# A four-layer convolution kernel: the shifted halves for the second convolutions go through transfers on SyncE's queue

## The chip, the cores and the metric

The program runs on all 8 cores of one Trainium2 chip. Each core works alone on one image of a batch of 8 (32 channels of 128 x 128, float32); no data passes between cores. The metric is the device time in microseconds (us) of the slowest core. Engines: TensorE (PE; its weight loads are shown apart as PEld), VectorE (DVE), ScalarE (ACT), GpSimd (POOL), SyncE (SP, which issues transfers and here does nothing else), and 16 DMA engines that carry the transfers. A turn below is one pass of a loop over the eight chunks of an image.

## What is computed

Four layers follow one another, each as `x = x + layer(_gn(x))`, where `_gn` with 32 groups of one channel each is a normalization of every channel over its image. Layer 0 is untouched by the change: its 1x1 and depthwise convolutions and its products in the frequency domain run before 150 us of the trace. The other three, cut to what matters here:

```python
# layer 1
dct_feat = gelu(conv3x3(x, conv_w, conv_b))
out = gelu(conv3x3(dct_feat, ddct_w, ddct_b)) + dct_feat
out_0 = resize(block_iddct(conv2d(out, dct_w, dct_b, stride=8, padding=2, dilation=2, groups=c)))
wgt = sigmoid(conv1x1(relu(conv3x3(x, w1_w, w1_b)), w3_w, w3_b))
return conv3x3(out_0 * wgt, after_w, after_b)
# layer 2
edge = resize(haar_edge(x))                      # (3a - b - c - d) / 2 over 2x2 blocks
h = bn(conv3x3(x, w1, b1)); h = where(h > 0, h, a_prelu * h)
return x + bn(conv3x3(h, w2, b2)) + edge
# layer 3
out = relu(bn(conv3x3(x, w1_eff)))               # w_eff: ten experts summed with alpha
return relu(bn(conv3x3(out, w2_eff)) + x)
```

## The kernel before

**Layout.** An image lies on 128 partitions as four interleaved row groups of 32 channels: partition 32r + c holds rows r, r+4, r+8 and so on of channel c, so 32 rows of 128 elements each. Eight chunks of four such rows are the unit of work (`CH = 8`, `QC = 4`); a chunk's result of 128 x 512 elements fills one PSUM bank.

**A 3x3 convolution** (`conv3x3`, line 603) is, for each chunk, 3 column offsets times 4 row groups, 12 calls that each give 32 output partitions (the trace shows two matmuls for each, 24 a chunk). Output rows of groups 1 and 2 find all their neighbours in one stack of rows. Groups 0 and 3 need a neighbour from the row before or after, and read a second buffer, the *shifted* one: its partitions 0 to 63 are a plain copy of the aligned buffer's, its partitions 64 to 127 a copy moved down by one row. Every convolution's input is therefore kept as a pair (aligned, shifted).

**Who writes the pairs.** A layer's normalized input (`nin`) is written by three engines at once: ACT the aligned buffer, POOL the lower half of the shifted one, DVE its upper half. The input of the second convolution of a stage (`feat` in layer 1's first stage, `hid` in the others) is written once, aligned, by one engine, and then copied: POOL's `lower` (line 1407) copies partitions 0 to 63 and DVE's `upper` (line 1067) partitions 64 to 127, a chunk at a time. For `feat` the same copies stand at lines 1491 and 1236. Each raises `hid_l` or `hid_u`, and TensorE's `wait_hid(s, n)` waits until the lower halves of chunks up to n + 1 and the upper halves up to n are there.

The four stages with such copies, in the order of the program:

- **Stage 0** (layer 1): `conv` at sampled columns (line 618), ACT's gelu to `feat` (line 943), copies, then the two `ddct` groups e = 0 and 1 (line 714, four chunks each), ACT's gelu of them (line 952), and then the eight chunks of `w1` (line 603), the first of which waits for the gelu of group e = 0.
- **Stage 1** (layer 1): TensorE does `w3` chunk by chunk (line 741), ACT its sigmoid (line 962). DVE's turn for chunk n: two interpolation steps (lines 1271, 1273), the product into `hid` (line 1277), a wait for that product, `upper(1, n)`. POOL copies beside it. Then the `after` convolution on TensorE and, only when DVE has ended its eight turns, its additions and statistics (lines 1283, 1071) for each chunk.
- **Stage 2** (layer 2): convolution `l2a`. DVE's turn: two Haar steps (line 1309), two steps of the PReLU (lines 1314, 1316), a wait, `upper(2, n)`. After `l2a`, TensorE makes four edge groups (line 774); group 2 waits for DVE's seventh Haar step and group 3 for the eighth. They come ahead of the convolution `l2b` in TensorE's order. DVE takes `l2b`'s results after it has handled the edge terms (lines 1321 to 1340, 1349), with POOL adding beside it (line 1518).
- **Stage 3** (layer 3): convolution `l3a`, ACT's relu to `hid` (line 985), copies, convolution `l3b`, DVE's last steps (lines 1373, 1375), stores.

Between layers a group normalization (DVE line 1041, TensorE line 432, POOL line 1391, DVE line 1052) lets nothing pass: it needs the statistics of the last chunk, and the next layer's normalization needs its result.

SyncE's program before: all loads from HBM, the last two of them (late constants, experts) once layer 0's products are done; then, from line 411 on, it only waits for the final chunks and stores them. The order of every engine's work is written out by hand.

Of the kernel before, what the change touches and what calls it, by code (L numbers as in the profile page):

```python
# [11 lines left out]
P = 128  # L12
# [5 lines left out]
CH = 8  # L18
QC = NQ // CH
# [91 lines left out]

GNB = 4
TABLE_BANKS = (5, 6, 7, 4)

RAW_PARTS = (0, CH // 4), (CH // 4, CH // 2), (CH // 2, 3 * CH // 4), (3 * CH // 4, CH - 1), (CH - 1, CH)

# [6 lines left out]
def build(nc, bands_in, rows_in, data_in, const_in, late_data_in, late_const_in, ktoep_in, qtoep_in, vtab_in, experts_in, out):  # L123
    ctx = ExitStack()
    with ctx:
# [3 lines left out]
        def sem(name):  # L129
            return ctx.enter_context(nc.semaphore(name))  # L130
# [66 lines left out]
        nin, hid = pair(0), pair(PAIR)  # L197

        WF = PHASES * (NI + 1)
        feat = tuple(region(PAIR + NQ * WP * n, (NQ + n) * WF).rearrange("p (q d i) -> p q d i", d=PHASES, i=NI + 1) for n in range(2))  # L200
# [35 lines left out]
        def by_pixel(bank):  # L236
# [39 lines left out]
        pads, nin_a, nin_l, nin_u = sem("pads"), sem("nin_a"), sem("nin_l"), sem("nin_u")  # L276
# [2 lines left out]
        dct_full, dct_ev, up_full, hor_ev, dif_ready, w3_full, gate_ev, interp, gated_a, after_full = (  # L279
            sem(n) for n in ("dct_full", "dct_ev", "up_full", "hor_ev", "dif_ready", "w3_full", "gate_ev",  # L280
                             "interp", "gated_a", "after_full"))
        hid_l, hid_u, hid_edge, hid_pads, x_half, x_upd = (sem(n) for n in ("hid_l", "hid_u", "hid_edge", "hid_pads", "x_half", "x_upd"))
        l2a_full, haar_ready, l2_h, l2_neg, prelu_a, edge_full, etmp_ev, etmp_pad, x_scale, x_nin, edge_near, x_pre, l2b_full = (
            sem(n) for n in ("l2a_full", "haar_ready", "l2_h", "l2_neg", "prelu_a", "edge_full", "etmp_ev", "etmp_pad",
                             "x_scale", "x_nin", "edge_near", "x_pre", "l2b_full"))
# [14 lines left out]
        def chunk(ap, n):  # L300

            return ap[:, QC * n:QC * (n + 1), :]

        def inner(ap, n, shift=0, p0=0, p1=P):

            return ap[p0:p1, QC * n + shift:QC * (n + 1) + shift, LEFT:LEFT + W]
# [77 lines left out]
        @block.sync  # L384
        def _(sp):

            for (n0, n1), land in zip(RAW_PARTS, raw_land):
                sp.dma_start(xs[:, BANK * n0:BANK * n1], bands_in[:, HALO * W + BANK * n0:HALO * W + BANK * n1]).then_inc(land, 16)
            sp.dma_start(const[:, :], const_in).then_inc(const_land, 16)
            sp.dma_start(xs_top, bands_in[:, 0:HALO * W]).then_inc(raw_above, 16)  # L390

            at = N_BASIS + N_QTOEP // 2
            sp.dma_start(region(0, at), qtoep_in[:, 0:at]).then_inc(qtoep_land, 16)
            sp.dma_start(data[:, :], data_in).then_inc(data_land, 16)
            sp.dma_start(region(at, N_QTOEP // 2), qtoep_in[:, at:]).then_inc(qtoep_rest, 16)
            sp.dma_start(xs[:, GR * W:], bands_in[:, (HALO + GR) * W:]).then_inc(raw_below, 16)
            sp.dma_start(region(kt_at, N_KTOEP), ktoep_in).then_inc(ktoep_land, 16)
            for h, m in enumerate(MKV):
                sp.dma_start(tvv[0:m, h].rearrange("p c m -> p (c m)"), vtab_in[sum(MKV[:h]):sum(MKV[:h + 1])]).then_inc(vtab_land, 16)
            sp.dma_start(late[:, :], late_data_in).then_inc(late_land, 16)  # L400

            sp.wait_ge(kvs_dve, 2)
            sp.wait_ge(qs_pool, 2)
            sp.wait_ge(kvs_act, 5)
            sp.dma_start(xs[:, 0:PIX], rows_in).then_inc(x_land, 16)

            sp.wait_ge(kv_full, 4 * STEPS)
            sp.dma_start(region(LATE, N_LATE_CONST), late_const_in).then_inc(late_land, 16)
            sp.dma_start(raw.rearrange("p e n -> p (e n)"), experts_in).then_inc(exp_land, 16)

            for n0, n1 in STORES:
                sp.wait_ge(x_upd, 2 * CH + n1)
                sp.dma_start(out[:, BANK * n0:BANK * n1], xs[:, BANK * n0:BANK * n1]).then_inc(stored, 16)
            sp.wait_ge(x_upd, 3 * CH + 1)
            sp.dma_start(half_of_last(out, 1), half_of_last(xs, 1)).then_inc(stored, 16)
            sp.wait_ge(stored, 16 * (len(STORES) + 1))
            sp.wait_ge(pool_stored, 16)

        @block.tensor
        def _(pe):  # L420
# [213 lines left out]

            def wait_hid(s, n):

                pe.wait_ge(hid_l, CH * s + min(n + 2, CH))
                pe.wait_ge(hid_u, CH * s + n + 1)

            pe.wait_ge(tk_zero, 1)  # L640
            keep_warm(GNB, 6)
# [64 lines left out]
            for e in range(2):  # L706
                wait_hid(0, 4 * e + 3)

                for t in range(TAPS):
                    for dx in range(3):  # L710
                        for r in (0, 2):
                            for s in range(2):
                                q0 = 8 * (2 * e + s)
# [279 lines left out]
        def _(dve):  # L993
# [68 lines left out]
                    nc.vector.tensor_scalar(nin[1][64:P, q0 + 1:q1 + 1, LEFT:LEFT + W], xq[64:P, q0:q1, :], rstd[64:P, :],  # L1062
                                            nmr[64:P, :], ALU.mult, ALU.add).then_inc(nin_u, 1)

            def upper(s, n):

                nc.vector.tensor_copy(inner(hid[1], n, 1, 64, P), inner(hid[0], n, 0, 64, P)).then_inc(hid_u, 1)  # L1067

            def stats_of(n):

                nc.vector.bn_stats(stats[:, n, :], flat(n)).then_inc(gn_chunk, 1)
# [161 lines left out]
            normalize_upper(1)  # L1233
            for n in range(CH):
                dve.wait_ge(gelu_a, n + 1)
                nc.vector.tensor_copy(feat[1][64:P, QC * n + 1:QC * (n + 1) + 1], feat[0][64:P, QC * n:QC * (n + 1)]).then_inc(hid_u, 1)
                if n == 0:
                    dve.wait_ge(exp_land, 16)
                sum_experts(n)
# [10 lines left out]
            for n in range(CH):  # L1250
                dve.wait_ge(w1_full, n + 1)
                if n == 0:
                    dve.wait_ge(samp_ready, 1)
                    dve.wait_ge(hid_l, CH)
                nc.vector.tensor_scalar(inner(hid[0], n), as_rows(ps[:, n, :]), d("w1_b"), 0.0, ALU.add, ALU.max
                                        ).then_inc(relu_ev, 1)
                if n < EXPERTS - CH:
                    sum_experts(CH + n)
                elif n < EXPERTS - CH + 2:
                    band_experts(n - (EXPERTS - CH))  # L1260
                if n == 4:
                    dve.wait_ge(dct_full, 1)
                    for h in range(2):
                        last = nc.vector.tensor_tensor(dtv[:, h, :], ps[:, 0, h * P:(h + 1) * P], d("dct_b"), ALU.add)
                    last.then_inc(dct_ev, 1)
            dve.wait_ge(hor_ev, 4)
            dve.wait_ge(dif_ready, 1)
            for n in range(CH):
                rows = ring_a[:, n % 2, :].rearrange("p (i a w) -> p i a w", a=2, w=W)
                i0 = 2 * n  # L1270
                nc.vector.scalar_tensor_tensor(rows[:, :, 0, :], dif[:, i0:i0 + 2, :], k("even"), horv[:, i0:i0 + 2, :],  # L1271
                                               ALU.mult, ALU.add)
                nc.vector.scalar_tensor_tensor(rows[:, :, 1, :], dif[:, i0 + 1:i0 + 3, :], k("odd"), horv[:, i0:i0 + 2, :],
                                               ALU.mult, ALU.add).then_inc(interp, 1)
                dve.wait_ge(interp, n + 1)
                dve.wait_ge(gate_ev, n + 1)
                nc.vector.tensor_tensor(inner(hid[0], n), as_rows(ring_a[:, n % 2, :]), as_rows(ring_b[:, n % 2, :]),  # L1277
                                        ALU.mult).then_inc(gated_a, 1)
                dve.wait_ge(gated_a, n + 1)
                upper(1, n)  # L1280
            for n in range(CH - 1):
                dve.wait_ge(after_full, n + 1)
                nc.vector.scalar_tensor_tensor(flat(n), ps[:, n, :], d("after_b"), flat(n), ALU.add, ALU.add).then_inc(x_upd, 1)
# [18 lines left out]
            for n in range(CH):  # L1302
# [4 lines left out]
                for to, src in zip(haar, nin):  # L1307
                    q0, q1 = QC * n, QC * (n + 1) if n < CH - 1 else to.shape[1]
# [6 lines left out]
                dve.wait_ge(l2_neg, n + 1)  # L1315
                nc.vector.scalar_tensor_tensor(inner(hid[0], n), as_rows(h), 0.0, as_rows(neg), ALU.max, ALU.add  # L1316
                                               ).then_inc(prelu_a, 1)
                dve.wait_ge(prelu_a, n + 1)
                upper(2, n)
            dve.wait_ge(etmp_ev, 4)  # L1320
            nc.vector.tensor_copy(etmp[:, :, 0:1], etmp[:, :, 1:2])
            nc.vector.tensor_copy(etmp[:, :, ETW - 1:ETW], etmp[:, :, ETW - 2:ETW - 1]).then_inc(etmp_pad, 1)
# [34 lines left out]
            group_norm(3)  # L1357
            normalize_upper(3)
            nc.vector.tensor_tensor(skip_bias, nmr, bn_t[:, 3:4], ALU.add).then_inc(l3_bias, 1)
            for n in range(CH):  # L1360
                dve.wait_ge(l3_a, n + 1)
                upper(3, n)

            for n in range(CH + 1):
                if n < CH - 1:
                    bank, part, x = ps[:, n, :], skip[:, BANK * n:BANK * (n + 1)], flat(n)
# [12 lines left out]
        def _(pool):  # L1379
# [13 lines left out]
            def normalize_lower(l):  # L1393
# [5 lines left out]
                for step in range(CH + 1):  # L1399
# [1 line left out]
                    q0, q1 = q0 + (step > 0), min(q1 + 1, NQ)  # L1401
                    nc.gpsimd.tensor_scalar(nin[1][0:64, q0:q1, LEFT:LEFT + W], xq[0:64, q0:q1, :], rstd[0:64, :],  # L1402
                                            nmr[0:64, :], ALU.mult, ALU.add).then_inc(nin_l, 1)

            def lower(s, n):

                nc.gpsimd.tensor_copy(inner(hid[1], n, 0, 0, 64), inner(hid[0], n, 0, 0, 64)).then_inc(hid_l, 1)  # L1407

            def cut_q(half):

# [75 lines left out]
            nc.gpsimd.memset(region(at, SAMP), 0.0).then_inc(pads, 1)  # L1486
            rstd_of(1)
            normalize_lower(1)
            for n in range(CH):
                pool.wait_ge(gelu_a, n + 1)  # L1490
                nc.gpsimd.tensor_copy(feat[1][0:64, QC * n:QC * (n + 1)], feat[0][0:64, QC * n:QC * (n + 1)]).then_inc(hid_l, 1)

            pool.wait_ge(ddct_full, 2)
            pool.wait_ge(samp_add, 1)
            for buf in hid:
# [5 lines left out]
            pool.wait_ge(hid_pads, 1)  # L1501
            pool.wait_ge(hor_ev, 4)
            nc.gpsimd.tensor_tensor(dif[:, 1:NI, :], horv[:, 1:NI, :], horv[:, 0:NI - 1, :], ALU.subtract).then_inc(dif_ready, 1)
            for n in range(CH):
                pool.wait_ge(gated_a, n + 1)
                lower(1, n)

            rstd_of(2)
            normalize_lower(2)
            for n in range(CH):  # L1510
                pool.wait_ge(prelu_a, n + 1)
                lower(2, n)
            for n in range(CH):
                e = etmp[:, QC * n:QC * (n + 1), :]
                pool.wait_ge(edge_near, n + 1)
# [4 lines left out]

            rstd_of(3)
            normalize_lower(3)
            for n in range(CH):
                pool.wait_ge(l3_a, n + 1)
                lower(3, n)
            pool.wait_ge(x_upd, 3 * CH)
            nc.gpsimd.dma_start(half_of_last(out, 0), half_of_last(xs, 0)).then_inc(pool_stored, 16)

# [194 lines left out]
```

## Time and profile before

| | |
|---|---|
| device time, median of 3 runs | 341.15 us (340.86 to 341.5) |
| the profiled execution: its own time | 342.38 us |
| its span on the slowest core (core 7) | 340.4 us |
| spans of the 8 cores | 336.1 to 340.4 us |
| busy, share of the span | PE 92%, DVE 66%, ACT 46%, POOL 37% |
| DMA share of 16 engines, hardware queue of SP | 13.8% |

The span runs from the first to the last instruction of a core; the execution's own time is 1.98 us longer. TensorE is nearly always busy, but the share says nothing on which gaps set the end; the chain of work that ended last does. PE's busy time also grows when its clock is low, so the granted clock (1.00 is full speed, 2.4 GHz; 0.50 is 1.2 GHz) is read beside it. In the rows, "L603 PE ... x24" is 24 instructions of line 603, and "[0.40 <-ACT arena L952]" means that the engine sat idle 0.40 us before this and was released by that instruction.

### The profile page before, as it was taken

Reading aid. Unit: us, or ns where it says so; the run is one execution under the profiler, and the core shown is the slowest. Engines: PE = TensorE matmul, PEld = TensorE weight load, DVE = VectorE, ACT = ScalarE, POOL = GpSimd, SP = SyncE. Lnnn points to the kernel's source line nnn. Section 1 sums busy time; section 2 is a strip of 40 time slices with the busy share of each in tenths; the row PEclk is TensorE's granted clock in tenths of the full one; section 3 lists DMA queues with packets and bytes.
Section 4 is the critical chain, followed back from the end, with each engine's and each line's share of the span. In section 5 each row is a group of like instructions: output and inputs, shape, how many; then the busy total and the mean of one; then the engine's idle time right before and its main releaser. Section 6 shows DMA issues by size and latency. Waiting matters only on the chain.

```text
span 340.4 us, 8449 instructions; the slowest of 8 cores (336.1 to 340.4 us)
## 1 busy us (share of the span) xinstructions
PE 314.0 (92%) x3638; PEld 197.9 (58%) x3638; DVE 224.7 (66%) x432; ACT 158.1 (46%) x279; POOL 124.7 (37%) x165
## 2 busy tenths in 40 slices
PE   8499999988989997789999999997997799999996
PEld 3399999975978986467773333244432234533343
DVE  2731525078988648968536618998999897871455
ACT  1345279697749777349342043200865200386200
POOL 1340255035403335949320043320833475473100
PEclk9789999999999999979999999999999699999999
DMA  7999000006000004100000000000000000000033
GB/s 200 304 258 232 7 2 4 0 2 248 1 2 2 2 4 131 34 0 5 2 4 2 0 2 0 1 2 0 2 2 0 2 0 3 0 2 2 2 123 125
DMA packets 3270, 14.57 MB, mean 43 GB/s; under 512 B 382, under 2 KB 894, under 8 KB 2590
## 3 DMA queue, kind: packets, MB, share of 16 engines
q1 hardware_dynamic: 3186, 13.91, 13.8%
q8 instruction: 29, 0.48, 0.6%
q0 software_dynamic: 48, 0.13, 0.1%
q14 instruction: 7, 0.06, 0.1%
HBM read 11.94 MB, written 2.10 MB: 41 GB/s over the span
## 4 chain that ended last, share of the span: by engine, by line
PE 58%; DVE 24%; ACT 8%; issue 4%; DMA 3%; POOL 1%; SPq 1%; DVEq 0%; POOLq 0%
PE ps L603 25%; PE ps L482 8%; PE ps L618 6%; PE ps L523 5%; ACT arena L837 4%; DMA arena<-q_toeplitz 3%; DVE arena L1309 3%; DVE arena L1062 3%; DVE arena L1113 2%; PE ps L490 2%; PE ps L459 2%; PE ps L445 2%; DVE arena L1277 2%; DVE arena L1271 1%; DVE arena L1316 1%
## 5 line engine op out<-in xcount | busy, mean ns | idle before, releaser
L603 PE MATMUL ps<-arena,late 128*32 128x512 f32 (+3 forms) x840 | 86.4, 568 | 0.5 <-ACT arena L952 0.4
L603 PEld LDWEIGHTS ps<-arena,late 128*32 128x32 f32 x840 | 32.7, 110 | 52.5 <-issue 49.8
L1088 DVE TENSOR_TENSOR arena<-ps,arena 64x256 f32<-64x256 f32 x64 | 27.0, 423 | 28.2 <-ACT arena L837 27.7
L603 PE MATMUL ps<-arena,l3w 128*32 128x512 f32 (+3 forms) x432 | 41.7, 546 | 0.3 <-DVE arena L1062 0.3
L824 ACT ACTIVATE arena<-ps 112x512 f32<-112x512 f32 (+2 forms) x56 | 31.9, 595 | 19.2 <-PE ps L482 9.6
L819 ACT ACTIVATE arena<-xs,small 128x512 f32<-128x512 f32 (+2 forms) x27 | 18.1, 755 | 45.0 <-DVE small L1052 45.0
L482 PE MATMUL ps<-data,arena 128*112 128x128 f32 (+1 forms) x320 | 36.3, 274 | 0.2 <-DVE arena L1151 0.2
L482 PEld LDWEIGHTS ps<-data,arena 128*112 128x112 f32 (+1 forms) x320 | 35.2, 172 | 1.7 <-issue 1.6
L1407 POOL COPY arena<-arena 64x512 f32<-64x512 f32 x24 | 20.6, 860 | 38.2 <-DVE arena L1316 15.8
L523 PE MATMUL ps<-arena,tk 112*64 112x128 f32 (+3 forms) x320 | 31.6, 253 | 2.0 <-ACT arena L842 1.9
L603 PEld LDWEIGHTS ps<-arena,l3w 128*32 128x32 f32 x432 | 17.9, 108 | 24.4 <-issue 23.3
L837 ACT ACTIVATE arena<-ps 32x512 f32<-32x512 f32 (+1 forms) x48 | 28.2, 588 | 8.3 <-PE ps L523 7.3
L523 PE MATMUL ps<-arena,tv 112*64 112x128 f32 (+3 forms) x320 | 31.7, 253 | 0.0
L523 PEld LDWEIGHTS ps<-arena,tk 112*64 112x64 f32 (+1 forms) x320 | 28.7, 136 | 4.6 <-issue 2.3
L1431 POOL TENSOR_TENSOR arena<-arena,data 128x256 f32<-128x256 f32 x16 | 11.7, 729 | 49.1 <-ACT arena L842 49.1
L523 PEld LDWEIGHTS ps<-arena,tv 112*64 112x64 f32 (+1 forms) x320 | 28.7, 136 | 0.0
L1402 POOL TENSOR_SCALAR arena<-xs,small 64x512 f32<-64x512 f32 (+2 forms) x27 | 22.8, 853 | 0.9 <-DVE small L1052 0.9
L1062 DVE TENSOR_SCALAR arena<-xs,small 64x512 f32<-64x512 f32 (+2 forms) x27 | 21.4, 863 | 0.1
L618 PE MATMUL ps<-arena,late 128*32 128x192 f32 (+4 forms) x432 | 20.5, 352 | 0.3 <-DVE arena L1062 0.3
L618 PEld LDWEIGHTS ps<-arena,late 128*32 128x32 f32 x432 | 15.4, 111 | 5.8 <-issue 1.1
L1067 DVE COPY arena<-arena 64x512 f32<-64x512 f32 x24 | 10.6, 441 | 12.3 <-ACT arena L985 11.7
L424 PE MATMUL ps<-tk 128*128 128x512 f32 x30 | 17.1, 703 | 1.5 <-DVE tk L1153 1.5
(140 smaller groups left out, 484.7 us busy)
## 6 DMA issues: line engine op xcount, KB each, us to landing
xs<-x_rows SPq DMA_DIRECT2D x1, 2048.0 KB, 8.0
arena<-k_toeplitz SPq DMA_DIRECT2D x1, 1568.0 KB, 17.5
xs<-x_bands SPq DMA_DIRECT2D x3, 512.0 KB, 6.5
out<-xs SPq DMA_DIRECT2D x3, 512.0 KB, 2.8
late<-late_weights SPq DMA_DIRECT2D x1, 1376.0 KB, 26.9
tv<-v_table SPq DMA_DIRECT2D x1, 896.0 KB
arena<-experts SPq DMA_DIRECT2D x1, 720.0 KB, 6.9
tv<-v_table SPq DMA_DIRECT2D x1, 672.0 KB
```

The lines of the kernel that those rows point to most:

```text
L424: nc.tensor.matmul(ps[:, bank, :], rows[:, 0:P], rows[:, 0:BANK], start=True, stop=True)
L482: last = nc.tensor.matmul(ps[0:m, job % WINDOW_BANKS, :].rearrange("p (c j g) -> p c j g", j=WJ, g=BLK)[:, :, j, :], kvs[:, WJ * wg + j, y ...
L523: last = nc.tensor.matmul(ps[NF * v:NF * (v + 1), b, c:BANK:nch], t[0:MKV[h], h, ch0 + c, :], kvt[0:MKV[h], s0:s1 + 1:s1 - s0, v, ch0 - CC ...
L603: last = nc.tensor.matmul(ps[C * r:C * (r + 1), n if bank is None else bank, W * q.start:W * q.stop], w[:, r, dx, :], buf[:, q0 + q.start: ...
L618: last = nc.tensor.matmul(o, w[:, r, dx, :], eighths(buf[:, q0 + q.start:q0 + q.stop, x0:x0 + W])[:, :, :, s0:s1], start=(dx == 0), stop=( ...
L819: nc.scalar.activation(nin[0][:, q0:q1, LEFT:LEFT + W], xq[:, q0:q1, :], ACT.Identity, bias=nmr, scale=rstd).then_inc(nin_a, 1)
L824: nc.scalar.activation(to, bank, ACT.Copy).then_inc(win_ev, 1)
L837: last = nc.scalar.activation(spec[to:to + p1 - p0, :, sub, ch0:ch0 + nch], bank[p0:p1], ACT.Copy)
L1062: nc.vector.tensor_scalar(nin[1][64:P, q0 + 1:q1 + 1, LEFT:LEFT + W], xq[64:P, q0:q1, :], rstd[64:P, :], nmr[64:P, :], ALU.mult, ALU.add). ...
L1088: last = nc.vector.tensor_tensor(part, bank[NF * s:NF * (s + 1)], part, ALU.mult)
L1402: nc.gpsimd.tensor_scalar(nin[1][0:64, q0:q1, LEFT:LEFT + W], xq[0:64, q0:q1, :], rstd[0:64, :], nmr[0:64, :], ALU.mult, ALU.add).then_inc ...
L1407: nc.gpsimd.tensor_copy(inner(hid[1], n, 0, 0, 64), inner(hid[0], n, 0, 0, 64)).then_inc(hid_l, 1)
```

## The change

Stages 0 to 3 no longer copy on DVE and POOL. SyncE issues, for each chunk, two transfers from SBUF to SBUF, one for each half of the partitions, as soon as the aligned chunk is written. A transfer on `hid` moves 64 partitions x 4 rows x 132 elements (the rows' pad columns included), which is 2112 bytes a partition; one on `feat` moves 1904 bytes a partition. Each raises one of four semaphores by 16, taken in turn by chunk, and SyncE waits for chunk n - 4 to have landed before it issues chunk n. TensorE waits for both transfers of chunk n + 1. DVE's `upper`, POOL's `lower`, and the two copies on `feat` are gone. SyncE's new work stands between the load of the experts and the final stores.

```diff
+HID_SEMS = 4
+        hid_land = [sem("hid_land%d" % n) for n in range(HID_SEMS)]
+        def shifted_copy(stage, n):
+            return hid_land[n % HID_SEMS], 32 * (CH // HID_SEMS * stage + n // HID_SEMS + 1)
@@ block.sync, after the load of the experts
+            def shift_rows(stage, bufs, ready):
+                for n in range(CH):
+                    land, done = shifted_copy(stage, n)
+                    if done > 32:
+                        sp.wait_ge(land, done - 32)
+                    sp.wait_ge(ready, n + 1)
+                    aligned, shifted = (b.rearrange("p q a b -> p q (a b)") if stage == 0 else b for b in bufs)
+                    q0, q1 = QC * n, QC * (n + 1)
+                    sp.dma_start(shifted[0:64, q0:q1], aligned[0:64, q0:q1]).then_inc(land, 16)
+                    sp.dma_start(shifted[64:P, q0 + 1:q1 + 1], aligned[64:P, q0:q1]).then_inc(land, 16)
+
+            sp.wait_ge(pads, 1)
+            shift_rows(0, feat, gelu_a)
+            sp.wait_ge(hid_pads, 1)
+            shift_rows(1, hid, gated_a)
+            shift_rows(2, hid, prelu_a)
+            shift_rows(3, hid, l3_a)
@@ block.tensor
             def wait_hid(s, n):
-                pe.wait_ge(hid_l, CH * s + min(n + 2, CH))
-                pe.wait_ge(hid_u, CH * s + n + 1)
+                for m in range(max(n - HID_SEMS + 2, 0), min(n + 2, CH)) if s == 0 else range(n, min(n + 2, CH)):
+                    pe.wait_ge(*shifted_copy(s, m))
@@ block.vector
-            def upper(s, n):
-                nc.vector.tensor_copy(inner(hid[1], n, 1, 64, P), inner(hid[0], n, 0, 64, P)).then_inc(hid_u, 1)
-                nc.vector.tensor_copy(feat[1][64:P, QC * n + 1:QC * (n + 1) + 1], feat[0][64:P, QC * n:QC * (n + 1)]).then_inc(hid_u, 1)
-                    dve.wait_ge(hid_l, CH)
+                    for m in range(CH - HID_SEMS, CH):
+                        dve.wait_ge(*shifted_copy(0, m))
-                dve.wait_ge(gated_a, n + 1)
-                upper(1, n)
-                dve.wait_ge(prelu_a, n + 1)
-                upper(2, n)
-            for n in range(CH):
-                dve.wait_ge(l3_a, n + 1)
-                upper(3, n)
@@ block.gpsimd
-            def lower(s, n):
-                nc.gpsimd.tensor_copy(inner(hid[1], n, 0, 0, 64), inner(hid[0], n, 0, 0, 64)).then_inc(hid_l, 1)
-                pool.wait_ge(gelu_a, n + 1)
-                nc.gpsimd.tensor_copy(feat[1][0:64, QC * n:QC * (n + 1)], feat[0][0:64, QC * n:QC * (n + 1)]).then_inc(hid_l, 1)
...
```

The lines left out remove POOL's three loops over `lower(1, n)`, `lower(2, n)` and `lower(3, n)` with their waits for `gated_a`, `prelu_a` and `l3_a`.

## Rows read from the trace of the kernel before

**Rows 1.** Spans and mean granted clock of the cores.
```profile
core 1: 339.9 us, clock 0.974
...
core 7: 340.4 us, clock 0.975
```

**Rows 2.** Chain that ended last, core 7: start us, us, what.
```profile
236.00 0.41 DVE small L1041
...
266.64 1.93 PE ps L774 x4
268.57 22.85 PE ps L603 x214
...
292.42 0.41 DVE small L1041
...
295.56 41.73 PE ps L603 x409
```

**Rows 3.** Timeline, stage 0: start us, us, engine, line, instructions [idle before].
```profile
174.20 4.17 PE L714 MATMUL ps<-arena,late 128*32 128x128 f32 x144
174.45 0.79 ACT L943 ACTIVATE arena<-ps,data 128x256 f32<-128x256 f32 x2 [1.73 <-PE ps L618]
...
178.77 13.13 PE L603 MATMUL ps<-arena,late 128*32 128x512 f32 x120 [0.40 <-ACT arena L952]
```

**Rows 4.** Timeline, stage 1: DVE's first turns, PE, and DVE's first addition.
```profile
205.84 0.48 DVE L1271 SCALAR_TENSOR_TENSOR arena<-arena 128x256 f32<-128x256 f32 x1
...
206.99 0.69 DVE L1277 TENSOR_TENSOR arena<-arena 128x512 f32<-128x512 f32 x1 [0.28 <-ACT arena L962]
...
207.72 0.42 DVE L1067 COPY arena<-arena 64x512 f32<-64x512 f32 x1
207.75 0.86 POOL L1407 COPY arena<-arena 64x512 f32<-64x512 f32 x1 [2.87 <-DVE arena L1277]
...
208.18 0.72 DVE L1271 SCALAR_TENSOR_TENSOR arena<-arena 128x256 f32<-128x256 f32 x1
...
210.51 0.72 DVE L1271 SCALAR_TENSOR_TENSOR arena<-arena 128x256 f32<-128x256 f32 x1
...
212.13 21.03 PE L603 MATMUL ps<-arena,late 128*32 128x512 f32 x216
...
224.52 0.75 DVE L1283 SCALAR_TENSOR_TENSOR xs<-ps,data,xs 128x512 f32<-128x512 f32 x1
```

**Rows 5.** Timeline, stage 2: first turn up to its copy, edge groups.
```profile
245.76 0.87 DVE L1309 SCALAR_TENSOR_TENSOR arena<-arena 128x256 f32<-128x256 f32 x2
...
247.78 0.42 DVE L1067 COPY arena<-arena 64x512 f32<-64x512 f32 x1
...
259.70 1.94 PE L774 MATMUL ps<-arena 128*32 128x64 f32 x18
...
263.84 1.07 PE L774 MATMUL ps<-arena 128*32 128x512 f32 x8 [2.20 <-DVE arena L1309]
```

**Rows 6.** A stretch of core 7: us, PE, PEld, DVE, ACT, POOL busy, clock, DMA.
```profile
268.00:270.00 2.00, 2.00 (x14) 0.61 (x10) 0.77 (x5) 0.60 (x1) 0.55 (x1) 0.50 0.00 0
```

**Rows 7.** Chains: first two rows core 2, last two core 1.
```profile
266.54 20.71 PE ps L603 x216
...
288.25 0.41 DVE small L1041
...
236.99 0.41 DVE small L1041
...
292.03 0.41 DVE small L1041
```

**Rows 8.** DMA issues: KB each, median us to landing; the last SP issue.
```profile
out<-xs SPq DMA_DIRECT2D x3, 512.0 KB, 2.8
...
out<-xs SPq DMA_DIRECT2D x1, 128.0 KB, 1.7
...
338.29 0.33 SPq L415 DMA_DIRECT2D out<-xs  x1
```

More of the change, by code:

```diff
@@ L281, in build @@
                              "interp", "gated_a", "after_full"))
-        hid_l, hid_u, hid_edge, hid_pads, x_half, x_upd = (sem(n) for n in ("hid_l", "hid_u", "hid_edge", "hid_pads", "x_half", "x_upd"))
+        hid_edge, hid_pads, x_half, x_upd = (sem(n) for n in ("hid_edge", "hid_pads", "x_half", "x_upd"))
+        hid_land = [sem("hid_land%d" % n) for n in range(HID_SEMS)]
         l2a_full, haar_ready, l2_h, l2_neg, prelu_a, edge_full, etmp_ev, etmp_pad, x_scale, x_nin, edge_near, x_pre, l2b_full = (
@@ L1488, in _ @@
             normalize_lower(1)
-            for n in range(CH):
-                pool.wait_ge(gelu_a, n + 1)
-                nc.gpsimd.tensor_copy(feat[1][0:64, QC * n:QC * (n + 1)], feat[0][0:64, QC * n:QC * (n + 1)]).then_inc(hid_l, 1)
             pool.wait_ge(ddct_full, 2)
@@ L1503, in _ @@
             nc.gpsimd.tensor_tensor(dif[:, 1:NI, :], horv[:, 1:NI, :], horv[:, 0:NI - 1, :], ALU.subtract).then_inc(dif_ready, 1)
-            for n in range(CH):
-                pool.wait_ge(gated_a, n + 1)
-                lower(1, n)
             rstd_of(2)
             normalize_lower(2)
-            for n in range(CH):
-                pool.wait_ge(prelu_a, n + 1)
-                lower(2, n)
             for n in range(CH):
@@ L1522, in _ @@
             normalize_lower(3)
-            for n in range(CH):
-                pool.wait_ge(l3_a, n + 1)
-                lower(3, n)
             pool.wait_ge(x_upd, 3 * CH)
```

## The prediction

> **What bounds the kernel now.** I read the cores first, then the chain that ended last, then the timeline of each stage that has the copies, then the clock by stretches, and last the transfers. The slowest core is core 7 with a span of 340.4 us, the next is core 1 with 339.9 [rows 1]. The chain is nearly all TensorE from 295.56 us to the end (stage 3) [rows 2], so nothing that only frees DVE or POOL helps there. Two of its stretches are not TensorE. The first ends at DVE's statistics at 236.00 [rows 2]: DVE is in its turns with the product and the copy until 224.52 and only then takes the results of the `after` convolution, of which TensorE has made chunks since 212.13 [rows 4]. The second is stage 2: TensorE waits 2.20 us for DVE's seventh Haar step [rows 5], a second time for the eighth until 266.64, and starts `l2b` at 268.57 [rows 2]. In that stretch the granted clock falls to 0.50, 1.2 GHz [rows 6]: the eight chunks of `l2b` take 22.85 us on core 7 [rows 2], and 20.71 on core 2 [rows 7], which kept its clock. So the copies matter through DVE in stages 1 and 2, and through the landing time where TensorE waits for a copy at once, in stage 0.
>
> **The landing time L**, from the end of the aligned write to the moment when the second transfer of a chunk has landed. No transfer inside SBUF is in the trace. The nearest rows are stores to HBM: 128 KB (a transfer on `hid` has 132 KB) land 1.7 us after issue, and the issue occupies SP 0.33 us [rows 8]. The second transfer is issued some 0.4 us after the first, so L = 0.05 + 0.4 + 1.7 = 2.15; I take 2.2. From below, 1.7 (second issue hidden, and SBUF may answer sooner than HBM). From above, 2.8 for the landing of 512 KB [rows 8] plus 0.45 gives 3.3, and since here 64 partitions feed each transfer, and a run may be as short as one row, I keep 3.7 as the far end. I choose near the lower end because in size the 128 KB row is the nearest by far.
>
> The Trainium skill ("DMA: Bandwidth & Descriptors", Rules for kernel authors) speaks against such a pair: two transfers to disjoint partition halves serialize, and one of 128 partitions should be used. With that page's fixed cost of about 2.0 us plus bytes over 436 GB/s (section on the anatomy of one DMA, fitted to GpSimd's path), my estimate from the page is 2.3 us each and some 3.1 us for the pair with the two issues; by it stage 0 would cost 0.9 us and stage 1 another 0.3 us more than below, and the time would be 335.3 us. The same page calls HBM the slowest target for the write's receipt, which speaks for less here; no row shows either.
>
> **Stage 0, a loss.** Gelu of chunk 7 ends at 174.45 + 0.79 = 175.24. The two `ddct` groups take 4.17 us together; the second ends at 178.77 - 0.40 = 178.37 and so starts at about 176.3 [rows 3]. It needs chunk 7's halves: after the change at 175.24 + 2.2 = 177.44, 1.1 us late. Of that, 0.40 us is given back, since `w1` waited that long for ACT already [rows 3]. What is queued behind the wait on TensorE is `ddct` 1, all of `w1` and `w3`, without a later gap, so +0.75 us for everything after. With L = 1.7 it is +0.25, with 3.7 +2.25. TensorE's idle time of 1.1 us follows 20 us of work, and I count no clock loss for it.
>
> **Stage 1, a gain at the tail.** A turn of DVE takes 210.51 - 208.18 = 2.33 us. The copy and the wait ahead of it are 208.18 - (206.99 + 0.69) = 0.50 us. With POOL's copy from 207.75 beside it the first interpolation step takes 0.72 us, without it, in the first turn, 0.48 [rows 4]: another 0.24. The new turn is 1.59 us, and the eighth product ends at 207.68 + 7 x 1.59 = 218.8 in place of 224. DVE then starts its additions 5.7 us earlier, but it catches up with TensorE, whose chunks come each 2.63 us (21.03 / 8) until 233.16 [rows 4]. From there the tail is that of stage 2 on core 2: `l2b` ends at 287.25, the aggregate starts at 288.25, 1.00 us later [rows 7]. So 234.2 in place of 236.00 [rows 2]: -1.8 us. The transfers must be in time: chunk 1 is written at 207.68 + 1.59 = 209.3 and TensorE wants it at 212.13 [rows 4], which covers L up to 2.8; each later chunk has 1.0 us more. With L = 3.7, 0.9 us of this gain is lost.
>
> **Stage 2, the main gain.** Two removals act on DVE's turn at once. Up to the copy its first turn, with POOL idle, takes 247.78 - 245.76 = 2.02 us [rows 5], and that is what every turn becomes. The eighth Haar step then ends at 245.76 + 7 x 2.02 + 0.9 = 260.8. What is late next? TensorE: `l2a` ends at 259.70, edge groups 0 and 1 take 1.94 us, so 261.64, and group 2 takes 1.07 [rows 5], so 262.7; the eighth step is already there, group 3 runs another 1.1 us, and `l2b` starts at 263.8 without a gap, in place of 268.57. Without a gap there is no fall of the clock: from the start of `l2b` to the statistics' aggregate it takes 288.25 - 266.54 = 21.7 us as on core 2 [rows 7], in place of 23.85 on core 7 [rows 2]. The aggregate starts at 285.5 in place of 292.42: -6.9 us, of which 4.8 from the earlier start and 2.1 from the clock. DVE's edge work keeps its distance from the start of `l2b`, as it hangs on ACT's eviction of edge group 3. Should DVE be slowed by the transfers as it was by POOL, its turns would be some 0.3 us longer, the eighth step would come at 263.0 and cost 0.3 us. Landing is no matter here: chunk 1 is written 14 us before `l2b` starts, chunk 7 some 17 us before it is wanted.
>
> **Stage 3 and the rest, nothing.** TensorE runs `l3a` and `l3b` back to back, 41.73 us [rows 2]; `l3b` finds chunks 0 to 2 long landed, and chunk 7, written at about 317.3, is wanted six chunks (15.7 us) later: that is the cover, and it would hold up to L = 14. SP's 64 issues of 0.33 to 0.45 us are 0.9 us a chunk at most against turns of 1.59 and more. Its final stores stand behind all of them in order, but the last shift is issued before 320 and the first store waits for `x_upd` beyond 322. POOL's lighter program ends ahead of each layer's normalization as before.
>
> **Sum.** On core 7: +0.75 - 1.8 - 6.9 = -7.95, to 332.45. The slowest core counts. Core 1 has its first aggregate at 236.99, a microsecond after core 7, and the second at 292.03 [rows 7], 55.04 us later; the new distance is 285.5 - 236.0 = 49.5 for any core, so it gains 5.54 + 1.05 = 6.6: 339.9 - 6.6 = 333.3. It becomes the slowest, and the span shrinks by 340.4 - 333.3 = 7.1 us. Against the profiled execution's own 342.38 that is 335.3. That execution is 1.23 us above the median of the runs shown, 341.15; I take the difference off the median: 334.05, say 334.1 us.
>
> **Rivals.**
> 1. *The landing is long but bounded* (L = 3.7). For it: half the partitions for each transfer, two in flight. Against: the 128 KB row. +1.5 in stage 0 and +0.9 in stage 1: 336.5 us. Chance 0.13.
> 2. *The clock stays low somewhere.* TensorE has a new gap in stage 0, and what makes a clock fall differs between cores (core 2 had its gaps in stage 2 too and kept it). If the slowest core still loses what core 1 lost, about 1.7 us, 335.8 us. Chance 0.10.
> 3. *The transfers cannot keep the pace: slower than before.* If a chunk's pair takes p us on the queue and not 0.4 to 0.9, the eighth chunk of stage 1 lands at 207.68 + 8p + 1.4 and TensorE wants it at 212.13 + 6 x 2.63 = 227.9: it is late by 8p - 18.8 us, nothing up to p = 2.35. That passes the whole gain of 7.1 at p = 3.25; stage 0, whose last chunk has no such cover, brings the point lower, to about 2.6 by my estimate. For it: the rows moved are pieces of a buffer, and if each run of a row goes by itself there are four or more to a partition. Against: 512 KB in 2.8 us against 128 KB in 1.7 [rows 8] is 0.4 us for each 128 KB more. The Trainium skill (same page, Specifications) puts full rate at 512 bytes and more; a `feat` run alone has 476. At p = 3.5 stage 1 alone gives 334.1 + 9.2 = 343.3 us. Chance 0.05.
> 4. *DVE's turns don't shrink*, because ACT's ring buffers set them: then only stage 0 is left, 341.9 us. Against: in both loops DVE shows hardly an idle gap, and ACT is released by DVE. Chance 0.03.
>
> **Numbers.** My forecast holds 0.69. The range reaches from L = 1.7 with core 7's full gain (332.6) past rivals 1 and 2 and part of their sum: 332.3 to 337.6. What a measurement here can tell from no change is 0.2%, 0.7 us. Faster: 0.69 + 0.13 + 0.10 + 0.01 = 0.93; slower 0.05 and half of rival 4: 0.06; within 0.2%: 0.01.
>
> **What would show it.** In the profile after: DVE turns of about 1.6 us in stage 1 and 2.0 in stage 2; edge group 3 without a gap and `l2b` about 20.7 us long at full clock; DVE's last statistics of stage 1 waiting for TensorE; a gap of about 1.1 us in front of the second `ddct` group that waits for DMA; landings near 1.7 us after issue. I would be wrong if landing is over 3 us, if short runs make thousands of small packets, if turns stay near 2.3 and 2.8 us, or if the clock falls elsewhere.

## The result, and the profile after

The changed kernel takes 335.6 us (median of 4 runs, 334.93 to 336.01) against 341.32 us before (4 runs, 340.86 to 341.93) in the same measurement: ratio 0.9829, 95% interval 0.9809 to 0.9849, so 5.7 us faster. On a second chip it was 334.94 us (5 runs) against 341.68: 0.9806, interval 0.9779 to 0.9833, 6.7 us. 334.1 had been forecast, 1.5 us less. The profiled execution took 335.39 us. One execution of r5 and one of r10 below, 379.35 and 354.26 us, in which cores of one die ran at a clock of 0.82 to 0.90, are left out of the times.

Spans and clock of the cores; these answer to [rows 1]. In this execution all eight have the same mean clock, and from 160 us on the granted clock is 1.00 on every core.

```profile
core 1: 333.6 us, clock 0.985
...
core 6: 332.0 us, clock 0.985
core 7: 333.1 us, clock 0.985
```

The chain that ended last, core 1 (start us, us, what), answers to [rows 2, 7]. `conv3x3` is now line 630, `w3` 768, the edge groups 801, the aggregate 1068. From the landing at 179 us on the chain is TensorE but for the normalizations: DVE's loops have left it, and a transfer stands in it.

```profile
176.10 0.46 SPq L428
...
176.60 2.31 DMA arena<-arena
179.04 2.18 PE ps L741 x64
181.22 13.00 PE ps L630 x116
...
207.43 7.09 PE ps L768 x16
...
214.62 20.97 PE ps L630 x204
...
236.60 0.41 DVE small L1068
...
260.47 3.38 PE ps L801 x24
263.86 20.80 PE ps L630 x212
...
285.66 0.41 DVE small L1068
```

The timeline of stage 0 answers to [rows 3]. TensorE waits 1.86 us ahead of the second `ddct` group, and what it waits for is the second transfer of chunk 7: gelu ends at 176.03, the two issues take SP 0.46 and 0.58 us, and `ddct` starts at 179.04, 3.0 us after the write.

```profile
175.24 0.79 ACT L970 ACTIVATE arena<-ps,data 128x256 f32<-128x256 f32 x2 [1.75 <-PE ps L645]
...
176.60 0.58 SPq L429 DMA_DIRECT2D arena<-arena  x1
...
179.04 2.18 PE L741 MATMUL ps<-arena,late 128*32 128x128 f32 x72 [1.86 <-DMA arena<-arena]
```

Stage 1 and stage 2 answer to [rows 4, 5]. DVE's turn is 211.44 - 209.92 = 1.52 us in stage 1 and 252.11 - 250.19 = 1.92 us in stage 2, where it was 2.33 and 2.7 to 2.9; the first step of a turn of stage 1 now takes 0.48 us in every turn. DVE waits for TensorE in its additions (the row of 230.40), where before it was behind.

```profile
209.92 0.48 DVE L1294 SCALAR_TENSOR_TENSOR arena<-arena 128x256 f32<-128x256 f32 x1
...
211.44 0.48 DVE L1294 SCALAR_TENSOR_TENSOR arena<-arena 128x256 f32<-128x256 f32 x1
...
230.40 0.75 DVE L1304 SCALAR_TENSOR_TENSOR xs<-ps,data,xs 128x512 f32<-128x512 f32 x1 [1.12 <-PE ps L630]
...
250.19 0.88 DVE L1330 SCALAR_TENSOR_TENSOR arena<-arena 128x256 f32<-128x256 f32 x2
...
252.11 0.88 DVE L1330 SCALAR_TENSOR_TENSOR arena<-arena 128x256 f32<-128x256 f32 x2
```

Where the time went is read best from stretches between marks of the program, worked out from the starts in each timeline: (A) first `ddct` group to `w1`, (B) `w3` to the `after` convolution, (C) that to the aggregate, (D) aggregate to the edge groups, which is `l2a`, (E) edge groups to `l2b`, (F) `l2b` to the next aggregate. All in us; of the experiments the slowest core is shown.

| kernel, core | A | B | C | D | E | F |
|---|---|---|---|---|---|---|
| before, core 7 | 4.57 | 7.09 | 23.87 | 23.70 | 8.62 | 24.10 |
| before, core 1 | 4.61 | 7.09 | 23.85 | 23.64 | 8.56 | 22.84 |
| before, core 2 | 4.57 | 7.09 | 23.88 | 25.13 | 5.88 | 21.92 |
| changed, core 1 | 6.04 | 7.26 | 21.98 | 23.65 | 3.47 | 21.94 |
| r2, stage 0 on engines | 4.58 | 7.33 | 22.00 | 23.67 | 3.46 | 21.90 |
| r3, only stage 2 | 4.59 | 7.09 | 23.87 | 25.13 | 3.44 | 21.92 |
| r4, before with warm gaps | 4.60 | 7.09 | 23.88 | 23.68 | 7.31 | 22.16 |
| r5, POOL keeps lower | 6.09 | 7.09 | 21.99 | 23.67 | 4.10 | 22.05 |
| r6, DVE keeps upper | 6.09 | 7.29 | 22.01 | 23.70 | 6.02 | 22.02 |
| r7, chunk 7 on engines | 4.61 | 7.24 | 22.00 | 23.69 | 3.47 | 21.89 |
| r8, chunk 1 too | 4.60 | 7.09 | 22.07 | 23.70 | 3.46 | 21.89 |
| r10, only stage 1 | 4.65 | 7.33 | 21.99 | 23.64 | 8.62 | 23.65 |

On core 1 the change gives A +1.43, B +0.17, C -1.87, D 0, E -5.09, F -0.90, in all -6.3 us, which is its span's 339.9 - 333.6. On the other cores of the changed kernel each stretch lies within 0.1 us of core 1's.

### The profile page after: what moved, and what is told of

Read it like the earlier page. It is cut to its first block, busy times and chain, and to the rows that moved or that the text cites. A ratio compares the mean times of both kernels' runs of the same rounds, so it can differ in the third digit from the quotient of the medians.

```text
span 333.6 us, 8486 instructions; the slowest of 8 cores (332.0 to 333.6 us)
## 1 busy us (share of the span) xinstructions
PE 311.4 (93%) x3638; PEld 199.9 (60%) x3638; DVE 204.1 (61%) x400; ACT 158.1 (47%) x279; POOL 97.4 (29%) x133
## 3 DMA queue, kind: packets, MB, share of 16 engines
q1 hardware_dynamic: 8306, 22.35, 25.1%
## 4 chain that ended last, share of the span: by engine, by line
PE 73%; DVE 9%; ACT 7%; DMA 4%; issue 2%; POOL 2%; SPq 1%; POOLq 0%
PE ps L630 38%; PE ps L509 9%; PE ps L645 6%; PE ps L550 5%; ACT arena L864 4%; DMA arena<-q_toeplitz 3%; DVE arena L1136 2%; PE ps L768 2%; PE ps L517 2%; PE ps L486 2%; PE ps L472 2%; ACT arena L869 1%; PE ps L568 1%; PE ps L619 1%; DVE small L1121 1%
## 5 line engine op out<-in xcount | busy, mean ns | idle before, releaser
L630 PE MATMUL ps<-arena,late 128*32 128x512 f32 (+3 forms) x840 | 84.2, 556 | 0.2
L630 PEld LDWEIGHTS ps<-arena,l3w 128*32 128x32 f32 x432 | 19.4, 108 | 22.9 <-issue 22.3
L1388 DVE SCALAR_TENSOR_TENSOR arena<-ps,small,arena 128x512 f32<-128x512 f32 (+1 forms) x9 | 6.2, 691 | 23.8 <-PE ps L630 23.8
L1519 POOL TENSOR_TENSOR xs<-xs,arena 128x256 f32<-128x256 f32 x16 | 12.3, 792 | 23.1 <-DVE xs L1350 23.1
```

The source lines that it names most:

```text
L630: last = nc.tensor.matmul(ps[C * r:C * (r + 1), n if bank is None else bank, W * q.start:W * q.stop], w[:, r, dx, :], buf[:, q0 + q.start: ...
L1519: last = nc.gpsimd.tensor_tensor(x, x, e[:, :, 2 * par:2 * par + W // 2], ALU.add)
```

## The experiments

The theory: a loss in stage 0 by the landing of its last chunk, a gain in the tail of stage 1, and the main gain in stage 2, where DVE's turns and through them TensorE's gaps and clock were the limit. In the kernels r2, r3, r5 to r8 and r10 each half has its own semaphores, and two lists say in which stages it goes by a transfer; the rest is copied as before the change.

**r1, the changed kernel again.**

> The changed kernel once more, as the reference point for the others on this chip. Both theories: 335.4 to 335.9 us, 5.4 to 6.0 us under the kernel before. In the slowest core: 1.8 us of waiting in front of the second ddct group, DVE turns of 1.52 us in stage 1 and 1.92 in stage 2, no gap in front of edge group 3.

334.94 us (334.27 to 335.74), ratio to before 0.9806, 0.5 us below the range that I expected. It is the reference on this chip for r2 to r4, whose kernel before took 341.68 us.

**r2, stage 0 back on the engines.**

```diff
+LOWER_DMA = (1, 2, 3)
+UPPER_DMA = (1, 2, 3)
```

> Stage 0's copies go back to DVE and POOL, stages 1 to 3 stay on the transfers. Theory: the landing of chunk 7 delays everything behind the second ddct group one for one, so this is 1.5 to 1.7 us faster than the changed kernel: 333.9 to 334.2 us. Rival: the delay of stage 0 is absorbed by a later wait, or DVE and POOL are needed free in stage 0; then the time stays within 0.5 us of the changed kernel's, 335.2 to 336.0 us.

333.93 us (333.69 to 334.02), ratio 0.9772 (0.9748 to 0.9797), 1.0 us under r1, with no run of one inside the range of the other. A falls from 6.04 to 4.58 us, by the 1.5 us expected. The median gains less than the 1.5 to 1.7 us expected: B is up to 0.3 us longer (7.21 to 7.55 us over the cores, for a reason that stays open), and the slowest core of the traced execution reached its first `ddct` group at 174.95 us, 0.5 us later than the slowest cores of r1 (0 and 3): its clock was 0.57 and 0.92 in the stretches 10 to 20 and 20 to 30 us, against 0.66 to 0.68 and 0.98 to 1.00 there. That lies in layer 0, which no kernel here changes. The rival falls: nothing later absorbs stage 0's loss.

**r3, only stage 2 on transfers.**

```diff
+LOWER_DMA = (2,)
+UPPER_DMA = (2,)
```

> Only stage 2 uses the transfers; stages 0, 1 and 3 copy on DVE and POOL as before. Theory: stage 2 holds the main gain (earlier edge groups and the clock), 5.5 us of it; stage 1's 1.9 us and stage 0's loss are both missing: 335.5 to 336.2 us. Rival: the gain is spread over the stages with the number of copies that left DVE and POOL; then a quarter to a third of 5.7 us is seen, 339.4 to 339.9 us.

336.06 us, 5.6 us under before (ratio 0.9840, 0.9813 to 0.9867): the main gain sits in stage 2. The time lies in the range that I expected, but I had not expected that D is 25.13 us here and not 23.65. With the tail of stage 1 unchanged TensorE waits for the aggregate as long as before, and the clock falls at the start of `l2a`. The chain of core 1 and the clock there (stretch, busy PE, PEld, DVE, ACT, POOL, clock, DMA):

```profile
239.67 21.68 PE ps L646 x216
261.35 3.45 PE ps L823 x24
264.81 20.71 PE ps L646 x216
```

```profile
238.00:240.00 2.00, 2.00 (x11) 0.48 (x13) 1.96 (x5) 1.81 (x4) 1.74 (x3) 0.50 0.00 0
240.00:242.00 2.00, 2.00 (x36) 1.25 (x31) 2.00 (x3) 2.00 (x3) 2.00 (x3) 0.65 0.03 8
```

Before the change cores 0, 2 and 3 had that loss too (D of 25.1), and it was free, because DVE set the pace of stage 2 anyway. These are the cores that kept their clock in `l2b`: as `l2a` ended later there, TensorE waited only 0.2 to 0.3 us for the seventh Haar step, where the others waited 1.7 to 2.2 us. Core 2 before the change:

```profile
262.67 1.07 PE L774 MATMUL ps<-arena 128*32 128x512 f32 x8 [0.30 <-DVE arena L1309]
```

Once DVE is fast, a loss in `l2a` is paid in full, and six of the eight cores of r3 pay it.

**r4, the kernel before with the gaps filled.** Two idle matmuls (the trace shows each as two) ahead of edge group 2 and one ahead of group 3, their results unused:

```diff
                 pe.wait_ge(l2_h, e + 1)
+                if e == 2:
+                    pe.wait_ge(l2_h, GNB + 2)
+                    keep_warm(GNB + 1, 2)
+                if e == 3:
+                    keep_warm(GNB + 1, 1)
```

> The kernel before, with its copies, and two idle matmul pairs in TensorE's wait for the seventh Haar step and one in the wait for the eighth (their result is read by nobody). Nothing starts earlier. Theory: of the gain of stage 2 about 2 us is the clock, which is lost on the slowest cores after those two gaps: 339.0 to 339.6 us, with l2b at 20.7 us on all cores. Rival: the clock follows from something else, or the slowest core is set elsewhere: 341.0 to 341.6 us, no change.

339.95 us (339.76 to 340.36), ratio 0.9953 (0.9934 to 0.9971), 1.7 us faster though no operation of the program was removed or moved. That is 0.35 us short of the 339.0 to 339.6 us that I expected. On the slowest core E + F are 29.5 us in place of 31.4 (core 1) and 32.7 (core 7). The clock stays at full speed where it was at 0.50 in [rows 6]; group 3 takes 1.07 us on every core, where cores 1, 5, 6 and 7 needed 1.93 or 1.94 and core 4 1.76 ([rows 2] for core 7):

```profile
265.37 1.12 PE L424 MATMUL ps<-tk 128*128 128x512 f32 x2
267.01 1.07 PE L779 MATMUL ps<-arena 128*32 128x512 f32 x10 [0.51 <-DVE arena L1314]
```

```profile
268.00:270.00 2.00, 2.00 (x25) 0.55 (x20) 1.68 (x6) 0.60 (x1) 0.87 (x1) 1.00 0.04 8
```

So of stage 2's 5.6 us some 1.7 are the clock; the prediction had 2.1 for core 7 and 1.7 for core 1.

**r5 and r6, one of the two copies at a time**, in stages 1 and 2 (before took 341.5 us on this chip).

```diff
+LOWER_DMA = (0, 3)            # r5: POOL keeps the lower half
+UPPER_DMA = (0, 1, 2, 3)
```

```diff
+LOWER_DMA = (0, 1, 2, 3)
+UPPER_DMA = (0, 3)            # r6: DVE keeps the upper half
```

> In stages 1 and 2 POOL keeps its copy of the lower half and only DVE's copy of the upper half goes to a transfer; stages 0 and 3 as in the changed kernel. Theory: POOL's copy lengthens DVE's two-input steps, so DVE's turns are 1.75 to 1.8 us in stage 1 (1.52 in the changed kernel) and 2.2 to 2.35 us in stage 2 (1.92), the eighth Haar step comes 0.2 to 0.4 us late for edge group 3: 335.0 to 335.6 us. Rival: DVE is not slowed by POOL and the turns stay 1.52 and 1.92 us: the changed kernel's 334.9 us.

> In stages 1 and 2 DVE keeps its copy of the upper half and only POOL's copy of the lower half goes to a transfer; stages 0 and 3 as in the changed kernel. Theory: the turns are longer by the copy and its wait, 0.5 us: about 2.0 us in stage 1 and 2.4 in stage 2; edge group 3 comes about 1.0 us late and the clock is kept: 335.6 to 336.4 us. Rival: the two copies count alike, and each alone gives half of stage 2's gain: about 338 us.

r5: 335.88 us (335.6 to 336.27, 3 runs), ratio 0.9848 (0.9824 to 0.9872), a little above the 335.0 to 335.6 expected. r6: 338.22 us, ratio 0.9915 (0.9894 to 0.9936). First r5's turn in stage 1, core 1, DVE and then POOL:

```profile
209.74 0.48 DVE L1327 SCALAR_TENSOR_TENSOR arena<-arena 128x256 f32<-128x256 f32 x1
210.13 0.83 DVE L1329 SCALAR_TENSOR_TENSOR arena<-arena 128x256 f32<-128x256 f32 x1
...
211.61 0.48 DVE L1327 SCALAR_TENSOR_TENSOR arena<-arena 128x256 f32<-128x256 f32 x1
```

```profile
209.89 0.80 POOL L1466 COPY arena<-arena 64x512 f32<-64x512 f32 x1 [2.90 <-DVE arena L1333]
```

DVE no longer copies, and still its turn is 1.87 us and not 1.52. The step that began before POOL's copy takes 0.48 us, the one that began during it 0.83: it ends 0.27 us after the copy. The Trainium skill ("SBUF — State Buffer", the section on SBUF's two separate sides) says that a DVE instruction with two SBUF inputs and a GpSimd instruction that reads SBUF exclude each other on one shared port, and that transfers use other ports. By that rule the trace agrees on both in stage 1: 0.83 beside POOL's copy, and 0.48 in every turn beside the transfers. In stage 2 the changed kernel's pair of Haar steps, with POOL idle, takes 0.87 us to begin with, up to 1.06 in later turns and up to 1.14 on cores 5 and 7; what lengthens it stays open, and it cost nothing there. In stage 2 r5's turn is 2.3 us, and group 3 waits 0.43 us.

r6's turn in stage 1 is 212.45 - 210.34 = 2.11 us, in stage 2 about 2.57. Its two gaps in TensorE (core 0):

```profile
262.81 1.07 PE L823 MATMUL ps<-arena 128*32 128x512 f32 x8 [0.66 <-DVE arena L1364]
265.37 1.07 PE L823 MATMUL ps<-arena 128*32 128x512 f32 x10 [1.50 <-DVE arena L1364]
```

r6 missed what I expected (335.6 to 336.4) by 1.8 us. In the changed kernel the eighth Haar step ends 0.7 us after the start of the first edge group (260.94 and 260.25 on core 1). Group 3, at 0.87 us a group, could start 2.6 us after it. In r5 and r6 group 3 follows the end of the step by 0.15 us, so the step has a slack of some 1.8 us. In r5 (core 1) it ends 3.1 us after the first group's start, 2.4 us later than in the changed kernel, 0.6 over the slack, which is r5's E of 4.10 against 3.47. In r6 (core 0) it ends 5.0 us after it, 4.3 us later, 2.5 over the slack, which is r6's 6.02. I had given the copy 0.5 us a turn; it costs 0.65, as the pair of Haar steps behind it takes 0.90 to 1.05 us and not 0.87, for a reason that stays open. The rival of two equal halves is not shown either, though r6 lies near its figure: r5's copy is worth a quarter of r6's in E, because only the first 1.8 us are free. With both copies (before, core 1) the step ends 6.7 us after the first group's start, 6.1 us later than in the changed kernel. Of that 4.3 us are over the slack; with the 0.86 us that group 3 loses by its clock this is E's 5.1 us.

**r7 and r8, the two places where TensorE waited for a landing.** r7 has one more list, of single chunks copied by the engines; r8 has it on top of r2.

```diff
+LAST_BY_ENGINES = ((0, 7),)   # r7: stage 0, chunk 7
```

```diff
+LOWER_DMA = (1, 2, 3)
+UPPER_DMA = (1, 2, 3)
+LAST_BY_ENGINES = ((1, 1),)   # r8: stage 1, chunk 1, and stage 0
```

> Only chunk 7 of stage 0 is copied by DVE and POOL; its chunks 0 to 6 and all of stages 1 to 3 use the transfers. Theory: stage 0 loses by the landing of its last chunk alone, so the second ddct group waits for nothing and w1 starts 4.6 us after the first group (6.06 in the changed kernel): 333.5 to 334.0 us, as with the whole stage on the engines. Rival: the queue falls behind in stage 0 and chunk 6 is late too; then 1 us or more of the wait stays: 334.6 us or more.

> Stage 0 and chunk 1 of stage 1 are copied by DVE and POOL, all the rest by transfers: both places where TensorE waits for a landing are gone. Theory: 0.2 to 0.4 us faster than with stage 0 alone on the engines (333.9 us), so 333.5 to 333.7 us, with 7.1 us between the start of w3 and the start of the after convolution. Rival: the first after convolution does not wait for chunk 1's landing and nothing is gained: 333.9 us.

r7: 333.61 us (333.38 to 334.03), ratio 0.9782 (0.9761 to 0.9802). One chunk of eight gives back all of stage 0's loss, A is 4.61; chunk 6, the last by transfer, is not late. B to F are the changed kernel's within 0.1 us, so the separate semaphores cost nothing. TensorE (core 2) goes through both groups in one row of 144 matmuls, without a wait; the 0.31 us behind them is a wait for ACT:

```profile
174.40 4.31 PE L763 MATMUL ps<-arena,late 128*32 128x128 f32 x144
...
179.01 3.22 PE L646 MATMUL ps<-arena,late 128*32 128x512 f32 x28 [0.31 <-ACT arena L1001]
```

r8: 333.88 us (333.25 to 334.19), ratio 0.9784. B falls to 7.09 as expected, but the time is 0.2 us above the 333.5 to 333.7 expected and not under r2's or r7's. The 0.16 us cannot be told from nothing in the total.

**r9, the landing by itself.** Nine transfers behind the last store, one at a time; seven go into a buffer that nobody reads any more, two to HBM.

```diff
             sp.wait_ge(pool_stored, 16)
+            sp.dma_start(spare[:, 0:256], xs[:, 0:256]).then_inc(probe, 16)
+            sp.wait_ge(probe, 16)
+            sp.dma_start(spare[0:64, 0:256], xs[0:64, 0:256]).then_inc(probe, 16)
...
```

> The changed kernel with nine transfers of its own after its last store, one at a time, each issued when the one before has landed, into a spare buffer that nobody reads: inside SBUF 128 partitions x 1 KB, 64 x 1 KB, 64 x 2112 bytes (the size of the change's), 128 x 2112 bytes, 64 x 4224 bytes, 128 x 8 bytes, and 64 partitions of four runs of 512 bytes; then stores to HBM of 128 x 1 KB and of 64 x 2112 bytes. The span gets some 20 us longer by them. Theory: the landing of 2.3 to 2.4 us in place of the 1.7 us of the last store comes from the bytes that each partition sends: 1.7 us for 1 KB whatever the target, 2.3 us for 2112 bytes, 3.2 us for 4224, and half or all partitions make no difference. Rival A: it is the target, and any transfer inside SBUF takes 2.3 us, 1 KB too. Rival B: it is the pair in flight together, and 2112 bytes alone land in 1.8 us.

The run took 354.72 us. From the issue's start to the landing, by the trace of core 7 (each once; the other seven cores agree within 0.1 us):

| transfer | bytes a partition | issue us | landing us |
|---|---|---|---|
| SBUF, 128 partitions | 8 | 0.48 | 1.7 |
| SBUF, 128 | 1024 | 0.49 | 2.0 |
| SBUF, 64 | 1024 | 0.46 | 1.9 |
| SBUF, 64 (the change's) | 2112 | 0.46 | 2.2 |
| SBUF, 128 | 2112 | 0.48 | 2.3 |
| SBUF, 64 | 4224 | 0.46 | 2.9 |
| SBUF, 64, four runs of 512 bytes | 2048 | 0.65 | 2.5 |
| HBM, 128 | 1024 | 0.34 | 1.7 |
| HBM, 64 | 2112 | 0.53 | 2.3 |

Bytes a partition set it: from 64 to 128 partitions it grows by 0.1 us, from 2112 to 4224 bytes a partition by 0.7. The 4224 bytes land in 2.9 us and not in the 3.2 expected. Inside SBUF 1 KB lands 0.2 to 0.3 us later than to HBM, of which 0.12 to 0.15 are the longer issue; 2112 bytes land alike. So rival A has a part in the 1 KB row. Rival B has little: alone 2.2, in pairs 2.3 to 2.4 us (48 transfers in this profile; the other rows are single):

```profile
arena<-arena SPq DMA_DIRECT2D x48, 132.0 KB, 2.4
...
late<-xs SPq DMA_DIRECT2D x1, 132.0 KB, 2.2
...
late<-xs SPq DMA_DIRECT2D x1, 1.0 KB, 1.7
```

The profile before the change has the same step between its stores of 1 KB a partition, 1.7 us [rows 8], and of 2 KB a partition:

```profile
out<-xs SPq DMA_DIRECT2D x1, 256.0 KB, 2.0
```

**r10, only stage 1.**

```diff
+LOWER_DMA = (1,)
+UPPER_DMA = (1,)
```

> Only stage 1 uses the transfers. Theory: the tail of stage 1 is 1.9 us shorter, 0.2 to 0.4 us of it goes to the landing of chunk 1, and l2a runs at full clock on every core; but DVE still sets the pace of stage 2, and the two waits there with the loss of clock behind them stay: 339.6 to 340.1 us. Rival: the clock lost in stage 2 comes from TensorE's idle time at the end of stage 1, and goes with it: 337.5 to 338.3 us.

339.98 us (9 runs) against 340.94, ratio 0.9959 (0.9939 to 0.9978). C is 21.9 to 22.0 and D 23.6 to 23.7 us on all cores, as expected. E and F stay long: DVE's pace holds in stage 2, and the clock is lost there (core 1):

```profile
265.51 1.94 PE L823 MATMUL ps<-arena 128*32 128x512 f32 x10 [1.66 <-DVE arena L1364]
```

```profile
266.00:268.00 2.00, 2.00 (x14) 0.67 (x10) 0.91 (x2) 0.48 (x1) 0.87 (x1) 0.50 0.03 8
```

The rival, by which the idle time at the end of stage 1 costs the clock of `l2b`, falls. Three cores of r10 (2, 3, 7) kept their clock with much the same gaps: they waited 1.76 to 1.79 us for the seventh step and 1.7 for the eighth, the five others 1.84 to 2.35 and 0.9 to 1.7. The length of the first wait does not decide it alone, as core 4 before the change lost its clock after 1.67 and 1.74 us; what does stays open.

## Why the prediction held, and where it was off

- **What bounds.** Right: DVE in stages 1 and 2, nothing in stage 3. From the second aggregate to the end it is 47.9 us before and after.
- **Landing time L: the step that failed.** I took 2.2 us from the end of the write. On core 1 the second transfer has landed 2.9 us after it (176.60 + 2.31 against 176.03), and `ddct` starts 3.0 us after it. Of the 0.8 us, 0.6 are the landing itself, 2.3 us and not 1.7; the first issue takes 0.46 us where the store's took 0.33, and TensorE starts 0.13 us behind the landing. I had taken the nearest row by its total, 128 KB [rows 8], but that store has 1 KB a partition. By r9 it is the bytes a partition that count, and the fitting row of the same view, the store of 256 KB with 2 KB a partition, said 2.0 us before and 2.5 after. The 2.3 us a transfer and 3.1 us for the pair that I had estimated from the Trainium skill and set aside were nearer, with their 335.3 us. By that rule (the Trainium skill, "DMA: Bandwidth & Descriptors", the anatomy of one DMA) the trace agrees for the change's transfers, with its 2.3 and 2.4, but not on what the time grows with: by total bytes 64 x 4224 and 128 x 2112 bytes would land alike, and r9 has 2.9 and 2.3 us. The measurement decides. That two halves serialize, which the prediction takes from the same page of the Trainium skill, shows as 0.1 to 0.2 us at most: the second transfer of a pair, issued some 0.5 us behind the first, lands in 2.4 us and one alone in 2.2. The rule of that page of the Trainium skill that HBM is the slowest target does not hold in r9's rows of 1 KB, 2.0 us inside SBUF and 1.7 to HBM; at 2112 bytes they are 2.2 and 2.3.
- **Stage 0.** The formula held with the right L: 3.0 - 1.45 = +1.5, measured A +1.43; forecast +0.75. r2 and r7 confirm place and size.
- **Stage 1.** Tail -1.87 for -1.8. With L above the 2.8 us of cover TensorE waits 0.17 us for chunk 1.
- **Stage 1 has a second gain that I missed.** Its shorter wait also keeps the clock in `l2a`. r3 shows what it is worth: 1.5 us on most cores, once DVE is out of the way. In the sum it did not show, since I carried over a stretch of 23.7 us from a core where that loss was absent.
- **Stage 2.** -5.98 us on core 1 for -5.54. The turns are 1.92 us for 2.02, which changes nothing, as the eighth step is in time either way; the edge groups follow at 0.87 us each and not 1.07, and E is 3.5 us for 4.1. Both removals were needed (r5, r6), and the clock's share is 1.7 us (r4).
- **Rivals.** 1, the long landing, was in part what came: L lies between my 2.2 and its 3.7. 2, the clock, did not come in the traced execution: 1.9 us of waiting in stage 0 cost none. Its ground, that core 2 had its gaps too and kept its clock, holds for one of the two gaps only: its second was 1.73 us as on the others, but its first 0.30 us, where core 7 had 2.20 (r3). In the executions of 335.81 and 336.01 us the slowest core has a mean clock of 0.980 and a span of 334.0 and 334.2 us, where most cores stand at 0.985; where it lost clock is not known, as neither was traced. 3, the queue's pace: 64 transfers add 5120 packets, 80 each, fewer than the 256 that a packet for each run of a row would make, and r7 shows the queue in time.
- **The sum and its base.** Against the profiled execution's own time the sum gave 335.3, and the profiled execution after took 335.39. Part of that agreement is luck: the landing cost 0.85 us more than forecast (A and B), and stage 2 and the tail of stage 1 gave back 0.5 us more. I then took the same 7.1 us off the median, 341.15. That was a mistake of base: the profiled execution lay 1.23 us above the median. Some 0.5 us of that is core 7, which lost more clock than the others (F of 24.10; without it core 1 would have been the slowest, with 339.9 us); the rest is the spread between executions. Over 12 executions before, on r1's chip, the slowest span went from 338.6 to 341.3 us; in 5 of the changed kernel from 332.5 to 334.0.

## What to carry to other kernels

A copy moved from an engine to a transfer here trades 0.5 to 0.9 us of an engine for some 3 us of delay (an issue and a landing), so it pays where the engine's loop sets the pace and the reader comes later, and loses one for one where the reader waits at once; keep the last chunk there on the engines. Count what leaves the shared pace: both the copy and the contention of the copy beside it, less the slack that the reader already has. A wait of TensorE in front of a long run of matmuls can cost time through the clock on top of its own length (1.5 us in r3's `l2a`), and whether that is paid depends on who sets the pace behind it.

## What the hardware showed that I had not expected

- Landing goes by bytes a partition: 1.7 us for 8 bytes, 1.9 to 2.0 for 1 KB, 2.2 to 2.3 for 2112 bytes, 2.9 for 4224; four runs of 512 bytes a partition land 0.3 us after one of 2112, of which 0.2 are the issue (r9).
- Two cores of one execution can lose clock in different places after the same wait at the end of stage 1, core 2 in `l2a` (D 25.13, F 21.92) and core 1 in `l2b` (D 23.64, F 22.84). Before the change every core lost it in one of the two and none in both; in the changed kernel, with both waits short, no traced core loses it in either.
- Idle matmuls in the two gaps made the old kernel 1.7 us faster (r4).
